# A transposed host copy of x, a new order of the second norm's work, table loads by hand and shifted bias pairs in a fused cross-attention and gated-attention kernel

### Which function is being tuned?

```python
x = x + xattn(layernorm(x), ctx, ctx)        # q, k, v with biases, softmax over 64 keys
xn = layernorm(x)
s = sigmoid(xn @ Ws)                          # 8 heads; the top 3 of a row keep their value, others are 0
q = heads(xn @ Wq); k, v = heads(xn @ Wkv)    # 8 heads of 64
attn = softmax(q @ k.T * 64**-0.5)            # 1024 x 1024 for each of 16 (batch, head) units
proj = einsum('bhtd,hde->bhte', attn @ v, Wo) + bo
x = x + einsum('bhte,bth->bte', proj, s)
```

### Which lines change?

The host passes x a second time, transposed (`x_t`, 2 MB), and it is fetched straight into `xnT` in two halves; the transposes of x on TensorE and their copies on ScalarE are gone. The first weights have other queues and semaphores: the key product waits for three transfers of its own. On ScalarE four one-column activations on a spare tile stand where a function table is to be loaded. In the second norm ScalarE takes the even tiles and VectorE the odd ones, batch 0's chain stands before batch 1's cross-attention copies on every engine, and value tiles stand before the logits. The transposes of the gates stand before value tile 14, and two of the first unit's maxima stand earlier. In the main loop bias pair r is computed in step r + 2 of unit 0 instead of r + 1, and pair 7 in unit 1. The bias split on GpSimd stands behind the x additions.

```diff
 
-            return bank(k) if k < 4 else unit_half(psO, k % 2)
+            return bank(k) if k < 2 else unit_half(psM if k < 4 else psO, k % 2)
...
+            def fetch_xT(b):
...
+
+            sp.dma_start(wq_sb[:, :, :], wq1.rearrange("(dd p) c -> p dd c", p=P)).then_inc(fold_landed, 16)
             fetch_x(0)
             fetch_x(1)
+            fetch_xT(0)
+            fetch_x(2)
+            fetch_x(3)
+            fetch_xT(1)
             fetch_wqk(0)
             sp.dma_start(ws_raw[:, :, :], ws2.rearrange("(cc p) h -> p cc h", p=P)).then_inc(small_landed, 16)
-            fetch_x(2)
-            fetch_x(3)
             sp.dma_start(wv_raw[:, :, :], wkv_heads[:, :, HD:2 * HD]).then_inc(wv_landed, 16)
 
...
             nc.gpsimd.memset(bo_raw[:, :], 0.0).then_inc(bo_cleared, 1)
+            nc.gpsimd.memset(gate_st[:, :].bitcast(F32), 0.0).then_inc(bo_split, 1)
             split_wqk(0)
...
 
-            nc.gpsimd.tensor_copy(bo_st[:, :], bo_raw[:, :]).then_inc(bo_split, 1)
-            pool.wait_ge(bo_split, 1)
-            nc.gpsimd.tensor_tensor(bo_st[DH:P, :], bo_raw[DH:P, :], bo_st[DH:P, :], ALU.subtract).then_inc(bo_split, 1)
-
-            pool.wait_ge(bo_split, 2)
-            nc.gpsimd.memset(gate_st[:, :].bitcast(F32), 0.0).then_inc(bo_split, 1)
             for g in range(NT // 2, G):
                 pool.wait_ge(cross_kept, g - NT // 2 + 1)
                 nc.gpsimd.tensor_tensor(x_sb[:, g, :], x_sb[:, g, :], xn[:, g, :], ALU.add).then_inc(x1b_done, 1)
+            nc.gpsimd.tensor_copy(bo_st[:, :], bo_raw[:, :]).then_inc(bo_split, 1)
+            pool.wait_ge(bo_split, 2)
+            nc.gpsimd.tensor_tensor(bo_st[DH:P, :], bo_raw[DH:P, :], bo_st[DH:P, :], ALU.subtract).then_inc(bo_split, 1)
             for r in range(G // 4):
...
-            act.dma_start(ctxT[:, :, :], ctx_t.rearrange("(cc p) k -> p cc k", p=P)).then_inc(fold_landed, 16)
-            act.dma_start(wkT[:, :, :], wk1_rows).then_inc(fold_landed, 16)
-            act.dma_start(bk_col[:, :], bk1).then_inc(fold_landed, 16)
-            act.dma_start(wq_sb[:, :, :], wq1.rearrange("(dd p) c -> p dd c", p=P)).then_inc(fold_landed, 16)
+            act.dma_start(ctxT[:, :, :], ctx_t.rearrange("(cc p) k -> p cc k", p=P)).then_inc(keys_landed, 16)
+            act.dma_start(wkT[:, :, :], wk1_rows).then_inc(keys_landed, 16)
+            act.dma_start(bk_col[:, :], bk1).then_inc(keys_landed, 16)
             act.dma_start(bq_col[:, :], bq1).then_inc(fold_landed, 16)
-            act.dma_start(wvT[:, :, :], wv1_rows).then_inc(v1_landed, 16)
-            act.dma_start(bv_sb[:, :], bv1.rearrange("(a c) -> a c", a=1)).then_inc(v1_landed, 16)
+
...
+            def load_table(function):
+
+                n = next(tables)
+                act.activation(spare[:, n:n + 1], zero[:, :], function)
...
-            keep_xnT(0)
-            keep_xnT(1)
+            act.wait_ge(consts_set, 3)
+            load_table(ACT.Sqrt)
...
+            act.dma_start(wvT[:, :, :], wv1_rows).then_inc(v1_landed, 16)
+            act.dma_start(bv_sb[:, :], bv1.rearrange("(a c) -> a c", a=1)).then_inc(v1_landed, 16)
...
-            for k in range(4, G // 2):
-                keep_xnT(k)
+            std(1)
+            load_table(ACT.Exp)
...
-            for b in range(B):
+
...
+            spread_v1(0)
             exp1(0)
+            spread_v1(1)
             keep_probT(0)
             exp1(1)
+            load_table(ACT.Sqrt)
...
-            for g in range(NT, G):
+            std(2)
+            norm(0)
+            norm(2)
+            keep_xT_hi(0)
+            norm(4)
+            keep_xT_hi(1)
+            norm(6)
+            keep_xT_hi(2)
+            keep_xT_hi(3)
+            for g in range(NT, NT + 4):
                 keep_cross(g)
-            std(2)
...
             for half in range(NH):
                 keep_hi(0, half, psM)
+            keep_cross(NT + 4)
+            keep_cross(NT + 5)
+            keep_v(0)
+            keep_cross(NT + 6)
+            keep_cross(NT + 7)
+            for g in range(1, 4):
+                keep_v(g)
             for c in range(2):
                 keep_logits(c)
...
             std(3)
             norm(NT)
-            norm(NT + 1)
-            keep_v(0)
             norm(NT + 2)
-            norm(NT + 3)
-            keep_v(1)
+            keep_v(4)
+            keep_xT_hi(4)
+            keep_xT_hi(5)
             norm(NT + 4)
-            norm(NT + 5)
-            keep_v(2)
-            keep_v(3)
-            for k in range(4, 8):
-                keep_xT_hi(k)
-                keep_v(k)
+            norm(NT + 6)
+            load_table(ACT.Exp)
+            keep_v(5)
+            keep_xT_hi(6)
+            keep_xT_hi(7)
+            keep_v(6)
+            keep_v(7)
             keep_logits(2)
             keep_logits(3)
...
-            for g in range(11, 14):
-                keep_v(g)
+            keep_v(11)
+            keep_v(12)
             keep_max(0)
-            keep_v(14)
+            keep_v(13)
             act.wait_ge(gate_turned, 1)
             act.copy(g_unitT[:, :, :], psO[:, HALF:HALF + 3 * P]).then_inc(gate_row, 1)
             act.wait_ge(gate_row, 1)
             act.dma_start(gate_d.rearrange("k r i -> r k i"), g_unitT[:, :, :]).then_inc(gate_stored, 16)
+            keep_v(14)
             keep_v(15)
...
+            dve.wait_ge(fold_landed, 32)
...
+            for b in range(B):
+                for g in range(b * NT, (b + 1) * NT):
+                    if g % 4 == 0:
...
+                    row_stats(b, g)
+                variances(b)
+            for b in range(B):
+                invert_std(b)
             shifted_scores1(0)
-            invert_std(1)
+            weights1(0)
             shifted_scores1(1)
-            weights1(0)
...
-            weights1(1)
             for g in range(NT // 2, NT):
                 dve.wait_ge(x1b_done, g - NT // 2 + 1)
                 row_stats(2, g)
             variances(2)
+            weights1(1)
             invert_std(2)
             shifts(2)
-            norm_rest(0)
-            for k in range(4):
-                keep_xT_lo(k)
...
+            norm(1)
+            norm(3)
+            keep_xT_lo(0)
+            norm(5)
+            keep_xT_lo(1)
+            norm(7)
+            keep_xT_lo(2)
+            keep_xT_lo(3)
...
+            def later_stats(some):
...
+            later_stats(range(NT, NT + 4))
             for half in range(NH):
                 keep_lo(0, half, psM)
-            invert_std(3)
-            shifts(3)
-            norm_rest(1)
+            later_stats(range(NT + 4, G))
+            variances(3)
 
...
             first = iter(range(NH * NT))
-            for k in range(4, 8):
-                keep_xT_lo(k)
-                first_maxima(2)
             first_maxima(2)
+            invert_std(3)
+            shifts(3)
+            norm(NT + 1)
+            norm(NT + 3)
+            first_maxima(2)
+            keep_xT_lo(4)
+            norm(NT + 5)
+            keep_xT_lo(5)
+            norm(NT + 7)
+            first_maxima(2)
+            keep_xT_lo(6)
+            keep_xT_lo(7)
+            first_maxima(6)
...
             keep_lo(1, 0, psO)
             first_maxima(2)
             keep_lo(1, 1, psO)
-            first_maxima(2)
             split_max(0)
...
-            BIAS_AT = (2, 5, 7, 10, 12)
+            BIAS_AT = (6, 8, 11, 13)
             for u in range(U - 1):
+                if u == 1:
+                    add_bias(7)
                 for m in range(NH * NT):
                     find_max(u + 1, m)
                     if u == 0 and m in BIAS_AT:
...
                 split_max(u + 1)
                 if u == 0:
+                    add_bias(4)
                     add_bias(5)
-                    add_bias(6)
...
                         keep_lo(u + 2, half)
                 if u == 0:
-                    add_bias(7)
+                    add_bias(6)
...
-                if r < ACT_NORMS // 2:
-                    pe.wait_ge(xn2_done, ACT_NORMS * b + 2 * r + 2)
-                else:
-                    pe.wait_ge(xn2b_done, (NT - ACT_NORMS) * (b + 1))
-
-
-                pe.wait_ge(cross_kept, (0, 0, 6, 8, 10, 12, 12, 12)[k])
-                if k >= 4:
-                    pe.wait_ge(logits_kept, min(k - 3, 2))
+                pe.wait_ge(xn2_done, k + 1)
+                pe.wait_ge(xn2b_done, k + 1)
+
+                if k == 0:
+                    pe.wait_ge(probT_kept, 2)
+                if k == 2:
+                    pe.wait_ge(sub1_done, B)
+                if 4 <= k < 6:
+                    pe.wait_ge(logits_kept, k - 3)
                 if k >= 6:
                     pe.wait_ge(xT_lo_kept, k - 1)
...
-            turn_x(0)
-            turn_x(1)
-            pe.wait_ge(fold_landed, 16 * 5)
+            pe.wait_ge(keys_landed, 16 * 3)
...
             mm.then_inc(kT_done, 1)
-            turn_x(2)
-            turn_x(3)
             pe.wait_ge(kT_kept, 2)
```

(194 more changed lines are left out.)

6 lines of the change are left out of this document (removed).

### Where does the old version spend its time?

How to read it: one execution, slowest core, us unless ns; L and a number is a source line. 1 busy time by engine, 2 the same in 40 slices (tenths; PEclk the granted TensorE clock), 3 DMA queues, 4 the chain that set the end, 5 groups by cost and what they waited for, 6 DMA issues and landing times.

```text
span 499.8 us, 6385 instructions
## 1 busy us (share of the span) xinstructions
PE 470.3 (94%) x2277; PEld 286.1 (57%) x2277; DVE 346.2 (69%) x612; ACT 235.9 (47%) x332; POOL 292.2 (58%) x165
## 2 busy tenths in 40 slices
PE   4976999599999999999999999999999999999997
PEld 4865776365555555555454555555555555554597
DVE  4676578367677787776868687878777686775632
ACT  2556855235354545454544535463545353546300
POOL 3642205475677676849594958596767767673000
PEclk9997999699999999999999999999999999999999
DMA  8000324403311111111111021011111111520323
GB/s 284 25 1 1 106 84 170 131 1 104 131 22 54 23 44 22 54 23 44 37 40 44 26 51 43 23 44 34 43 36 28 44 22 45 123 88 3 106 88 106
DMA packets 24417, 29.95 MB, mean 60 GB/s; under 512 B 10753, under 2 KB 17570, under 8 KB 23970
## 3 DMA queue, kind: packets, MB, share of 16 engines
q1 hardware_dynamic: 21456, 24.24, 17.0%
q0 software_dynamic: 1152, 4.19, 2.2%
q10 hardware_dynamic: 1778, 1.12, 0.7%
HBM read 16.49 MB, written 8.65 MB: 50 GB/s over the span
## 4 chain that ended last, share of the span: by engine, by line
PE 66%; DVE 20%; ACT 7%; issue 3%; DMA 3%; ACTq 0%; SPq 0%; DVEq 0%
PE psO L1291 19%; PE psM L1154 12%; PE psS L1261 9%; PE psS L1273 9%; DVE row_max L860 5%; DVE k L802 4%; DVE qq L797 4%; DVE kk L801 4%; ACT prob L682 3%; PE psO L1307 3%; PE psS L1180 3%; PE psM L1136 2%; PE psM L1073 2%; ACT qq L581 1%; PE psM L1318 1%
## 5 line engine op out<-in xcount | busy, mean ns | idle before, releaser
L464 POOL TENSOR_TENSOR acc<-acc,prob 128x1024 f32<-128x1024 f32 x90 | 214.1, 2379 | 61.0 <-ACT prob L682 54.7
L860 DVE TENSOR_REDUCE row_max<-psM 128x1 f32<-128x512 f32 x256 | 169.5, 688 | 72.7 <-PE psM L1154 68.7
L682 ACT ACTIVATE prob<-psS 128x1024 f32<-128x1024 f32 x128 | 130.8, 1023 | 148.1 <-PE psS L1273 148.1
L1291 PE MATMUL psO<-prob,v_raw 128*64 128x512 f32 x512 | 123.8, 605 | 0.0
L1154 PE MATMUL psM<-kk,qq 128*128 128x512 f32 x256 | 102.0, 431 | 4.1 <-DVE row_max L860 1.4
L1261 PE MATMUL psS<-qq,kk 128*128 128x512 f32 x256 | 83.0, 405 | 0.0
L1273 PE MATMUL psS<-qm,k 66*128 66x512 f32 x256 | 81.1, 398 | 0.0
L1154 PEld LDWEIGHTS psM<-kk,qq 128*128 128x128 f32 x256 | 45.2, 190 | 61.4 <-issue 41.1
L1291 PEld LDWEIGHTS psO<-prob,v_raw 128*64 128x64 f32 x512 | 31.1, 136 | 56.4 <-issue 50.0
L464 POOL TENSOR_TENSOR acc<-prob 128x1024 f32<-128x1024 f32 x15 | 35.4, 2358 | 44.5 <-ACT prob L682 44.4
L1261 PEld LDWEIGHTS psS<-qq,kk 128*128 128x128 f32 x256 | 47.4, 191 | 23.9 <-issue 12.2
(11 more groups left out here) (180 smaller groups left out, 511.2 us busy)
## 6 DMA issues: line engine op xcount, KB each, us to landing
qm<-qq SPq DMA_DIRECT2D x16, 256.0 KB, 3.0
v_d<-xnT POOLq DMA_DIRECT2D x8, 512.0 KB, 3.5
v_raw<-v_d SPq DMA_DIRECT2D x16, 256.0 KB, 2.9
wide<-weight_d SPq DMA_DIRECT2D x32, 128.0 KB, 2.9
x_sb<-in_x_dram SPq DMA_DIRECT2D x4, 512.0 KB, 6.7
base_d<-x_sb SPq DMA_DIRECT2D x1, 2048.0 KB, 8.1
wo_raw<-in_L_ffn_Wo_dram SPq DMA_DIRECT2D x2, 512.0 KB, 6.2
base<-base_d SPq DMA_DIRECT2D x1, 1024.0 KB, 8.7
```

What stands on the lines that cost most here:

```text
L464: nc.gpsimd.tensor_tensor(acc[:, u % 2, :], *ins, ALU.add).then_inc(sum_done, 1)
L682: act.activation(prob[:, s % NPB, :], psS[:, s % 2, :], ACT.Exp, scale=SCALE).then_inc(exp_done, 1)
L860: dve.reduce_max(row_max[:, m // NH, m % NH:m % NH + 1], unit_half(psM, m % NH), AX.X).then_inc(max_found, 1)
L1291: mm = pe.matmul(unit_half(psO, u % 2)[half * DH:(half + 1) * DH, :], v_raw[u % NS][:, t, :], unit_half(prob[:, (NT * u + t) % NPB, :], ha ...
```

### What were the times without the change?

| | |
|---|---|
| median of 3 runs | 502.36 us (502.23 to 506.85) |
| the profiled execution's own time | 501.58 us |
| its span in the profile | 499.8 us |
| busy: TensorE, VectorE, ScalarE, GpSimd | 470.3, 346.2, 235.9, 292.2 us |
| mean granted clock of TensorE | 0.983 |

### What was expected?

TensorE was taken as full from 45.7 us except one hole, with a chain across engines setting the pace before; 5 + 2.5 - 1 + 4.5 + 2 = 13 us, so 502.4 - 13 = 489.4 us; predicted 489.5, range 485 to 495.

### Did it help?

New time over old: 1.0046, so close to no change.

| | before | after |
|---|---|---|
| median of 20 runs | 502.02 us | 504.37 us |
| lowest and highest | 500.54, 506.85 us | 501.51, 508.51 us |
| span of the profiled execution | 499.8 us | 501.6 us |
| ratio, 95% interval | | 1.0046 (1.0025 to 1.0067) |

The kernel became slower by half a per cent, where 13 us less were forecast. In all ratios here, executions over 1.5% above the fastest of the same kernel are left out.

The account below looks back on a forecast made before the run.

Parts of the forecast that it names:

- The scores start 3 us earlier: Start of kernel: without the transposes and with three transfers to wait for, the first scores (16.08 us) start 3 us earlier.
- The start gains 5 us in all: Start of kernel: scores 3 us earlier, plus some 2 us from a table load and copies lost before second scores and exponential.
- The new 2 MB land in time: Start of kernel: the added 2 MB transfer of x_t should land in time, allowing about 5 us gained.
- The second norm gains 2.5 us: Second norm: with batch 0 first, batch 1's copies and the 1.28 us table load leave its path, about 2.5 us.
- The full stretch gives back 1 us: Full TensorE stretch behind the second norm: same work, 1 us given back for waits on the new order.
- The hole gives 6.5 us: Bias pair 0's 5.07 us wait for the gates from DRAM: 4.5 us gained, plus 2 us of slow clock behind it.
- The transfers hold up weights and scores, near 503 us: Rival: x_t transfers cost 6 us or more, reordered norms and maxima starve TensorE, gains cancel; within 1% 0.05, slower 0.02.

### Why the forecast of 13 us less was wrong

**Main cause.** The change took away the transposes of x that TensorE did while it waited for weights, and with them what had brought its clock up before the first long chain of products. In the changed kernel the score products of both batches, the products for v and the first output products all took about twice their time, from 13.9 to about 35 us: the first batch's scores (32 instructions in the trace) took 7.06 us instead of 3.71. With the first 16 transposes put back, unused, the kernel took 0.9899 of the time before instead of 1.0046 (about 7.4 us less), the scores starting at the same 13.89 us and taking 3.75 us. With five unused 128x512 products in TensorE's first wait instead it took 0.9857 (9.5 us less). The Trainium skill says in "TensorE: Matmul & The Clock Gate", "What's actually happening": "the default state is throttled, and activity releases the throttle"; the runs with added work agree. Being busy was not enough, though: in the changed kernel TensorE worked without a break from 13.9 to 31.4 us and its products stayed slow. With the five unused products placed right ahead of the scores instead, on the path, the scores took 3.68 us and the kernel 0.9964. The Trainium skill holds in "TensorE: Matmul & The Clock Gate", "Part 4: PE-mode transpose", that a transpose "doesn't count as PE-busy the same way"; the run with the transposes back does not bear that out here, since with them, around the same key products, the products got twice as fast before 13 us and without them not until 35 us.

Point by point:

- **"The scores start 3 us earlier."** 2.2 us: 13.89 us against 16.08, and the key product at 7.44 against 9.05. Right in kind.
- **"The start gains 5 us in all."** The step that failed. It costed the removed work as only a gain and took the durations of what remained from a trace in which that work had run. The first output products started 4.07 us later instead of 5 us earlier, a miss of 9.1 us. With the early products added they started at 23.15 us, 4.2 us earlier than before, near the forecast 5, and with the transposes put back at 25.59 us.
- **"The new 2 MB land in time."** True for the changed kernel, whose first scores waited last for ScalarE's copy of the folded keys. With x_t as the only change the key product, still waiting for five transfers, started at 12.21 us instead of 9.05. Even the last of the three that the changed kernel waits for landed 7.9 us after its issue there, against 5.5 in the changed kernel. So the smaller semaphore and the other queues together keep the transfers off the path; they were not tried apart.
- **"The second norm gains 2.5 us."** 1.8 us (16.17 us instead of 17.94 between the first output products and the first projection). Right in kind; the new order of the norm was not run alone. The table load was not gone but moved: 1.08 us of it, at 35.27 us, still stood on the chain of waits, ahead of the copies of batch 0.
- **"The full stretch gives back 1 us."** 3.1 us. From the first projection to the gates' transposes it took 41.96 us instead of 40.22, and one value tile of 1.37 us had moved out of it. The granted clock was 0.50 in both kernels for 6.6 to 6.7 us near the second norm. Before, it ended at 47.6 us, in the middle of the projection; after, it ran from 45.9 to 52.5 us and the projection's 12 products took 5.31 us. In the run with the early products the clock was up at that place, the projection took 3.03 us, and the part up to the gates 39.70 us instead of 41.96. In the kernel before the projection took 4.12 us, so 1.2 of the 3.1 us are the clock. The other 1.9 us stand against the 1 us forecast for waits; the trace shows 1.2 us of them, in front of the transposes of batch 1's normalised tiles, where the kernel before has no wait.
- **"The hole gives 6.5 us."** 4.5 us. From the gates' transposes to unit 0's first denominators it took 36.54 us instead of 39.71, with one value tile of 1.37 us more in it. The wait shrank by 3.5 us (5.07 to 1.56) instead of 4.5. Work of 4.4 us had been put ahead of it, but bias pair 0 started 10.2 us behind the gates' transposes instead of 9.3: the store of the gates to DRAM landed 3.1 us after its issue instead of 2.1. This wait is not steady: with the transposes put back the store took 4.1 us and the wait was 4.10 us. The clock gave its 2 us: it read 1.00 behind the wait instead of 0.54, and TensorE was busy for 31.25 us with the work that took 33.25 before (32.62 us less the value tile's 1.37). What the sum left out is that the bias pairs then meet VectorE at other places: TensorE waited four times for its additions, 1.9 us in all, 1.2 us of it for pair 7, against 0.2 us before. With this part alone on the kernel before, the gain was 1.7 us (0.9965), and the clock still fell behind the shorter wait (0.58).
- **"The transfers hold up weights and scores, near 503 us"**, the strongest way to the other side: the time was near, the mechanism was another. In the run with early products the transfers were the same and the time fell. Its second half, that the new order makes TensorE wait where it was full, holds for about 2 us (the 1.9 us above).

The range of 485 to 495 us failed mainly by the first step, 9.1 us off. The other parts were right in kind and gave less than forecast: with the clock brought up by the early products the changed kernel had a median of 494.75 us in four executions, just inside the range, and unit 0's denominators came 8.75 us earlier than before, not 13. With the transposes put back the median was 497.63 us, outside it.

### What carries over to other kernels?

Before work is taken off TensorE ahead of a chain of products, ask what clock the chain will run at. In a trace, compare the mean duration of one product before and after the change, not the busy share. Where the engine only waits for its first inputs, some unused products cost little: here five of them delayed the first real product by 1.7 us and the kernel took 9.5 us less. A long wait behind them can undo it. On the kernel before, with only the transposed copy of x added, the same five products were followed by a wait of 2.74 us, and the granted clock read 0.50 again behind it. When transfers are added at the start, give the first product a semaphore that counts only what it reads, and look at what is queued beside those transfers. A bias step moved away from one wait needs its other partners moved too, or the wait comes back in front of another engine.

### What was not expected of the hardware?

The granted clock of the profile read 1.00 from the start of the kernel while the score products took 221 ns each, the time that they take where it reads 0.50 (219 ns in a later stretch of another run), against 115 to 118 ns at the high level. In these traces the column reads 1.00 up to its first fall, whatever the products take. So the profile's PEclk of 9 in the first slices does not say that TensorE was fast there.

The clock could also fall while TensorE hardly paused. With the transposes back it read 0.50 from 22 to 28 us, behind 32 and 16 score products with the v products between them and one wait of 0.41 us. In the kernel before the transposes of x stood between the two groups of scores, and both took 3.8 us. With the early products the order on TensorE was the same as with the transposes back, and the 16 score products behind that place took 1.90 us, with no fall. The profiled execution with the transposes back was also the longest of its ten (500.35 us, median 497.63), so the others may not have fallen there. What decides it was not tried.
